# Four-layer graph transformer on one core: the spread of the inverse softmax sums moves from VectorE to ScalarE

## The diff under test

In both eight-head layers the copy that spreads the inverse sums leaves VectorE's `invert` and becomes ScalarE's `spread_inverse`, with the same two waits. VectorE keeps the reciprocal. ScalarE runs it behind the first exponential of a pass, one place ahead of two copies of turned probabilities.

```diff
@@ def invert(n), VectorE
                     dve.wait_ge(s_probs, ITEMS * g + GROUP_ITEMS + GROUP * (t + 1))
                     nc.vector.reciprocal(sums, sums).then_inc(s_reciprocal, 1)
-                    dve.wait_ge(s_reciprocal, n + 1)
-                    if n:
-
-                        dve.wait_ge(s_side, index["factor", n - 1] + 1)
-                    nc.vector.tensor_copy(
-                        inverse[:].rearrange("p g (h d) -> p g h d", d=HEAD_DIM),
-                        sums.rearrange("p (g h) -> p g h", h=GROUP).unsqueeze(3)
-                        .to_broadcast([P, GROUPS, GROUP, HEAD_DIM])).then_inc(s_inverse, 1)
@@ ScalarE
+                def spread_inverse(n):
+                    if n is None:
+                        return
+                    g, t = divmod(n, TILES)
+                    act.wait_ge(s_reciprocal, n + 1)
+                    if n:
+
+                        act.wait_ge(s_side, index["factor", n - 1] + 1)
+                    nc.scalar.copy(
+                        inverse[:].rearrange("p g (h d) -> p g h d", d=HEAD_DIM),
+                        row_sum[:, g % 2, t, :].rearrange("p (g h) -> p g h", h=GROUP).unsqueeze(3)
+                        .to_broadcast([P, GROUPS, GROUP, HEAD_DIM])).then_inc(s_inverse, 1)
@@ ScalarE, the order of a pass
                     exponential(item - 1)
+                    spread_inverse(output_tile(p + 1))
                     copy_half(act, nc.scalar.copy, half - 4, s_copied_act)
                     copy_half(act, nc.scalar.copy, half - 3, s_copied_act)
                     exponential(item)
```

## The computation

```python
q = (x @ Wq + bq).reshape(b, n, H, HD)          # H = 8, HD = 32
k = (x @ Wk + bk).reshape(b, n, H, HD)
v = (x @ Wv + bv).reshape(b, n, H, HD)
scores = jnp.einsum('bnhd,bmhd->bhnm', q, k) * scale
scores = jnp.where(mask, jnp.float32(-jnp.inf), scores)
attn = jax.nn.softmax(scores, axis=-1)
h = jnp.einsum('bhnm,bmhd->bnhd', attn, v).reshape(b, n, d)
h = h @ Wo + bo
y = h + x
...
```

## Where the time went without the edit

| what | value |
|---|---|
| time, median of 3 runs | 3996.89 us (3995.15 to 3997.66) |
| the profiled execution's own time | 3994.6 us |
| its span in the profile | 3992.5 us |
| mean granted TensorE clock | 0.988 |
| busy share of the span: PE, DVE, ACT, POOL | 97%, 77%, 67%, 46% |
| first layer, 200 to 1100 us: PE, DVE, ACT, POOL busy | 888.87, 756.08, 811.28, 551.09 us of 900 |
| last layer, 3100 to 3900 us: PE, DVE, ACT, POOL busy | 796.53, 704.21, 731.50, 212.16 us of 800 |

### Profiler output for the unedited kernel

The page is one execution under the profiler, slowest core; times in us unless marked ns, Lnnn a source line. Parts: engine busy times, 40 slices in busy tenths (PEclk is TensorE's granted clock), DMA queues, the critical chain, the costliest instruction groups (busy, mean ns, idle before and its releaser), DMA issues. The chain is left out here.

```text
span 3992.5 us, 99953 instructions
## 1 busy us (share of the span) xinstructions
PE 3864.2 (97%) x39008; PEld 3368.9 (84%) x39008; DVE 3062.9 (77%) x6268; ACT 2681.3 (67%) x5110; POOL 1823.4 (46%) x1365
## 2 busy tenths in 40 slices
PE   7999999999998999999999999997999999999998
PEld 5788888888886998889898989896888888888886
DVE  6788888888877776566666666665788888888888
ACT  5898998998996322233333333332999998998997
POOL 8648548548541111166666666665123123123121
PEclk9999999999998999999999999998999999999999
DMA  5324324323322112033333333333333333433320
GB/s 142 82 74 105 96 75 105 98 76 102 91 60 67 43 43 84 30 108 100 94 97 97 95 97 94 97 109 120 82 90 94 94 92 93 100 87 91 94 76 28
DMA packets 191972, 349.85 MB, mean 88 GB/s; under 512 B 29713, under 2 KB 133521, under 8 KB 191505
## 3 DMA queue, kind: packets, MB, share of 16 engines
q1 hardware_dynamic: 187856, 339.13, 30.3%
q10 hardware_dynamic: 3648, 4.33, 0.4%
HBM read 200.75 MB, written 41.94 MB: 61 GB/s over the span
## 5 line engine op out<-in xcount | busy, mean ns | idle before, releaser
L745 DVE CUSTOM_DVE_ANT_0 l_probs<-l_scores,l_penalty 128x1024 f32<-128x1024 f32 x1024 | 1238.5, 1218 | 59.8 <-PE l_turned L572 41.4
L928 ACT ACTIVATE l_probs<-l_probs,l_row_min 128x1024 f32<-128x1024 f32 x1024 | 1187.1, 1159 | 58.1 <-DVE l_row_min L745 41.1
L572 PE MATMUL l_turned<-shared_ident,l_probs 128*128 128x128 f32 x8192 | 1088.5, 275 | 15.1 <-DVE l_probs_t L721 7.9
L572 PEld LDWEIGHTS l_turned<-shared_ident,l_probs 128*128 128x128 f32 x8192 | 921.5, 141 | 183.1 <-issue 99.6
L721 ACT COPY l_probs_t<-l_turned 128x512 f32<-128x512 f32 x1536 | 848.7, 589 | 74.1 <-PE l_turned L572 72.3
L551 PE MATMUL l_scores<-l_k_stack,l_q_stack 96*128 96x512 f32 x2048 | 704.1, 431 | 28.8 <-DVE l_row_min L745 14.7
L1473 POOL TENSOR_SCALAR l_penalty<-shared_part_low 128x1024 f32<-128x1024 int32 x128 | 467.6, 3653 | 364.9 <-DVE l_row_min L1661 286.0
L591 PE MATMUL l_summed<-l_probs_t,l_values 128*32 128x128 f32 x16384 | 500.3, 274 | 1.5 <-ACT l_probs_t L721 1.5
L721 DVE COPY l_probs_t<-l_turned 128x512 f32<-128x512 f32 x512 | 352.2, 688 | 183.8 <-PE l_turned L572 180.4
L1612 ACT ACTIVATE l_probs<-l_probs,l_row_min 128x1024 f32<-128x1024 f32 x128 | 147.5, 1152 | 500.4 <-DVE l_row_min L1661 500.4
L122 POOL TENSOR_SCALAR l_moments<-l_moments 128x1 f32<-128x1 f32 x256 | 77.4, 302 | 885.1 <-DVE l_moments L117 884.5
(11 more groups left out here) (219 smaller groups left out, 7924.6 us busy)
## 6 DMA issues: line engine op xcount, KB each, us to landing
l_penalty<-adj SPq DMA_DIRECT2D x128, 512.0 KB, 3.7
shared_part_low<-adj SPq DMA_DIRECT2D x128, 512.0 KB, 3.8
l_k_stack<-shared_part_high SPq DMA_DIRECT2D x256, 128.0 KB, 2.4
l_q_stack<-shared_part_high SPq DMA_DIRECT2D x240, 128.0 KB, 2.4
l_k_stack<-shared_part_low SPq DMA_DIRECT2D x128, 128.0 KB, 2.4
shared_part_high<-after SPq DMA_DIRECT2D x16, 1024.0 KB, 7.0
after<-l_result SPq DMA_DIRECT2D x128, 128.0 KB, 3.7
l_q_stack<-shared_part_low SPq DMA_DIRECT2D x120, 128.0 KB, 2.4
```

Of the source, the lines that this page charges most:

```text
L572: op = nc.tensor.transpose(turned[half % 2][:, j * P:(j + 1) * P], probs[:, item % RING, k * P:(k + 1) * P], ident[:])
L745: nc.vector.tensor_tensor_reduce(out=probs[:, item % RING, :], in0=scores[item % 2][:], in1=penalty[:, tile, :], scale=1.0, scalar=3.0e38, ...
L928: nc.scalar.activation(probs[:, item % RING, :], probs[:, item % RING, :], ACT.Exp, bias=row_min[:, head:head + 1], scale=-1.0, accum_out= ...
```

## Expected

TensorE was taken to bound both eight-head layers, with gaps where score matmuls wait for VectorE's row minimum. 3997 us less 16 us (12 first layer, 4 last) plus 2 us for ScalarE gave 3983 us, range 3969 to 3996.

## Measured

Change in run time: -0.76%.

| | before | after |
|---|---|---|
| time, median (range) | 3996.02 us (3992.69 to 3998.03) | 3965.64 us (3961.99 to 3968.25) |
| span of the profiled execution | 3992.5 us | 3966.3 us |
| DVE busy, instructions | 3062.9 us, 6268 | 3032.7 us, 6140 |
| ACT busy, instructions | 2681.3 us, 5110 | 2697.8 us, 5238 |
| idle time of score loads and score matmuls for the row minimum, whole span | 79.5 us | 48.8 us |

The ratio is 0.9924 (0.9911 to 0.9937): 30.4 us less. The spans of the two profiled executions are 26.2 us apart. 16.4 us of it lie ahead of the first layer's last tile, and 12.2 us between the first and the last tile of the last layer; the layers between kept their length within 3 us.

What follows compares the result with a forecast made beforehand.

Steps and rivals of the forecast that it cites:

- TensorE waits for VectorE's row minimum behind the copy: Both eight-head layers: score matmuls idle for VectorE's minimum, taken after the copy; first layer's score weight loads wait 31.8 us.
- the 16 us that the forecast had set aside for another place in the order: First layer: score loads' wait behind the multiplication of the heads, 0.33 us in each of 49 tiles, not counted for the copy.
- The copy is held up by GpSimd in the first layer: First layer: the copy averages 577 ns, once 1.96 us, ending with a GpSimd penalty operation of 2.40 us.
- most of the 14 us above 0.29 us a copy come off: First layer's 49 copies: 14 of 28.3 us exceed 0.29 us each; most should come off TensorE's wait.
- An earlier start by some 0.45 us: VectorE's next minimum starts earlier by the copy plus the gap behind it, gaining a little where a score still waits.
- 12 us for the first layer, 4 us for the last: Gain counted for taking the copy and its wait off VectorE in the two eight-head layers, 16 us together.
- In the last layer the copy costs no more than 0.29 us: Last layer: VectorE's copy of the inverse sums takes only its 0.29 us, unlike in the first layer.
- ScalarE's copy costs 2 us: ScalarE gains 128 copies, 51 us of work; 2 us charged, as its next exponential waits for the minimum anyway.
- The feared delay of 0.1 us a pass: Rival: ScalarE waits for reciprocals or delays turned probabilities; 0.1 us in 128 passes beyond the gain, about 4010 us; slower 0.09.

## Looking back

### Why the time fell twice as far as forecast

The kernel took 3965.6 us, 30.4 us less than before; the forecast was 3983 us, some 13 less. The main cause of the gain is that VectorE's copy of the inverse softmax sums stood ahead of work that TensorE waits for: the next row minima, and behind them the addition that frees the PSUM bank of TensorE's side work (the projections and transposes for the next batch). In most tiles its removal brings the minimum 0.33 us nearer to the reciprocal (0.44 us before, 0.11 us after). With GpSimd's penalties made for the first of eight batches only, in both kernels, moving the copy to ScalarE is worth 16.6 us, spread over the tiles of both layers. In the full kernels it is worth 13.8 us more, because there the copy is held up behind GpSimd's operations: up to 1.96 us in place of 0.29 us.

- TensorE waits for VectorE's row minimum behind the copy: right. The score matmuls' idle time for the minimum in the first layer went from 10.5 us to nothing, and their weight loads' from 31.8 to 18.3 us, near the 16 us that the forecast had set aside for another place in the order.
- The copy is held up by GpSimd in the first layer, and most of the 14 us above 0.29 us a copy come off: the mechanism is right. With GpSimd kept quiet and the copy left on VectorE the first layer got 15.1 us shorter. The change did not keep all of that, as the last point tells: over both layers it gained 13.8 us from the hold-ups.
- An earlier start by some 0.45 us gives a little more where a score still waits; 12 us for the first layer, 4 us for the last: this is the step that failed, and most of all its 4 us. With the change in the first layer alone the kernel gained 17.0 us, and the last layer gave the other 12 to 13 us. The "little more" was the larger half, 16.6 us in all, 0.07 to 0.18 us in nearly every tile. The forecast looked only at score matmuls and at recorded waits, and the earlier start is 0.33 us in most tiles, not 0.45. With GpSimd quiet 9.7 of the 17.3 us between the first and last tiles of the layers came at the first matmuls of side work, which wait for the addition behind the minima, and there no wait was recorded. Between the two quiet kernels the same 39008 matmuls lost 10.2 us of TensorE's recorded busy time (3859.6 to 3849.4 us) and only 3.8 us of its idle time. So most of the gain lay in what the trace counts as busy.
- In the last layer the copy costs no more than 0.29 us: wrong, a single row was taken for all. The last layer's 64 copies averaged 351 ns, up to 1.1 us, 3.6 us above 0.29 us each.
- ScalarE's copy costs 2 us: near. With the spread left out altogether the kernel took 3961.6 us, about 4 us less than with it, at the edge of what these runs tell apart. The feared delay of 0.1 us a pass did not come. ScalarE is busy 92 to 93% of the two stretches.
- Not foreseen: part of the hold-ups moved rather than went. In the first layer VectorE's subtraction for `heads_low` rose from 420 to 673 ns a piece, up to 2.6 us. The copies of turned probabilities behind it came late, and TensorE's transposes waited for them. With GpSimd quiet the changed kernel takes 3958.6 us, 7 us less. Without this the gain would have been larger still.

Whether the place or the engine counts can be told from the kernel that keeps the copy on VectorE but behind the next two minima. It gained 9.5 us, nearly all in the last layer, where a tile gained about half of what the change gives. There it gained as much at the score matmuls as the change does (5.3 and 5.1 us) and nothing at the side work, where the change gains 5.0 us; that is the whole distance between their 7.2 and 12.2 us. In the first layer it freed the score matmuls as well: their idle time for the minimum went from 12.3 us to nothing. But the copy, held up there as before (620 ns a piece), now stood ahead of the addition that frees the side work's bank, and the side work's idle time for that addition went from nothing to 13.0 us. So the place counts, and this place was not free either; no place on VectorE behind the addition was tried.

### What to carry to other kernels

Where an engine that looks saturated waits in every pass for a second one, follow everything that stands behind the changed instruction on the second engine, up to each point where the first one waits for it: buffers that are freed count as much as results. Neither the time taken out of the second engine's order nor the recorded idle time is the gain: in these runs the one was larger and the other smaller. With GpSimd quiet 0.33 us taken out of a tile gave 0.13 us, and the idle time recorded on TensorE accounts for 3.8 us of the 14.0 us between the two quiet traces. A slowdown is no measure of a speed-up either: 10.7 us of copy time added at this place cost 8.8 us, while of the time taken out with GpSimd quiet less than half came back. When an instruction's maximum is far above its median, look at what ran beside it on the other engines, and look at minimum, median and maximum per stage and not at one row. A hold-up that is taken from one instruction may land on the next of the same kind: look for that one too before the gain is summed.

### What the runs showed of the hardware

- A VectorE copy from SBUF to SBUF in float32 (128x256, 0.29 us) that starts while a GpSimd operation runs can stand still to the end of it: 1.96 us, ending 0.15 us behind a GpSimd operation of 2.40 us. A tensor_scalar with a scalar from SBUF does the same (0.354 us alone, up to 1.960 us), and so does a tensor_tensor with both inputs in SBUF (0.42 us alone, up to 2.59 us). ScalarE's copy of the same tile was 389 to 407 ns in all 128 cases. The Trainium skill's page "SBUF — State Buffer", section "SBUF: two separate sides", says that VectorE and GpSimd share one pair of ports under an exclusive lock, held for the whole instruction, and that ScalarE waits for nobody. A VectorE operation in a two-port mode needs that lock, and so does one with two SBUF inputs, the latter only against a GpSimd operation that reads SBUF. The traces agree with it on all four.
- VectorE operations with an input in PSUM were not held up. In the kernel before, the row minimum, which reads the scores in PSUM and the penalty in SBUF, took 1.20 to 1.23 us in all its 471 uses between 150 and 1265 us, while GpSimd was busy 551 of 900 us there.
- On VectorE an instruction that depends on the one ahead starts later than one that does not: the copy started 0.23 us after the reciprocal, the minimum without a copy between them 0.11 us after it. With the 0.29 us copy the minimum started 0.44 us after the reciprocal in most tiles, and 0.72 us in one.
